# Cross-attention and expert block on eight cores: exponentials and values in two fp16 parts, denominators on TensorE

## The chip, the cores and the metric

The kernel runs on the 8 cores of one Trainium2 chip (two dies of four cores). Each core computes 2 of the 16 batch entries and no core needs another's result. The time is the device time of the slowest core in microseconds (us). Three runs of the kernel before gave 424.69, 426.39 and 427.11 us; the median is 426.39.

The engines are PE (TensorE; its weight loads are listed apart as PEld), DVE (VectorE), ACT (ScalarE), POOL (GpSimd) and SP, which issues the DMAs. Each engine works through its own queue in order and waits on semaphores.

## The reference

Per batch entry, x has 256 tokens of 128 channels and the context 1601 tokens of 128 channels. An attention block with 16 query heads and 4 key/value heads of 64 channels is followed by a mixture of 8 experts of which each token uses 2. Cut to what matters:

```python
Q = rope((layernorm(x) @ Wq) as 16 heads);  K = rope((ctx @ Wk) as 4 heads);  V = (ctx @ Wv) as 4 heads
scores = einsum('bhqd,bhkd->bhqk', Q, K) * scale + rel_pos_bias[:, |i - j|]
attn   = softmax(where(mask, scores, -1e9))
x = x + tanh(g_xattn) * (einsum('bhqk,bhkd->bhqd', attn, V) as [b, m, H*D]) @ Wo
xn = layernorm(x);  probs = softmax(xn @ gate_w.T);  top 2 experts, weights renormalised
x = x + tanh(g_ffn) * sum over the 2 experts of w * (gelu(xn @ w1 + b1) @ w2 + b2)
```

Everything is fp32 in the reference. Where the kernel uses fp16 it keeps a number as the sum of a high part (the fp16 rounding) and a low part (fp16 of the remainder), and multiplies such numbers as high x high + low x high + high x low, which is three products.

## The kernel before

**Units and steps.** The attention is done in `UNITS` = 8 units u = 0 to 7, one per batch entry and key/value head. A unit has 4 query heads x 256 queries = 1024 columns and is done in `KT` = 13 steps t = 0 to 12, one per tile of 128 keys (the last has 65). In step t PE computes the scores of tile t+1 in fp16 parts: for each half of 512 columns a product with the high parts (line 767) and one with the low parts (line 772), into one of two PSUM buffers `st0` and `st1` of two banks each. In the tiles 0 to 4 DVE adds the position bias in place (line 1074). ACT takes the exponential into a ring of four fp32 tiles `E` (`exp`, line 563). PE multiplies a tile of `E` with the values (`times_v`, line 790): two fp32 products of 64 output rows and 512 columns, one for each half of the columns, the first into partitions 0 to 63 of bank `op` and the second into partitions 64 to 127. The two together are called a group here. POOL adds the tiles of `E` up (`add`, lines 438 and 443), and once per unit PE sums that over the partitions with a matrix of ones (`denominator`, line 806) into bank `mp`. ACT then copies `op` out (line 569) and takes the reciprocal as exp(-ln) (lines 578 and 580), POOL multiplies (line 468), and PE applies Wo (`out_proj`, line 817), which DVE adds to x (line 1096).

**The work for later units, woven into the steps.** The softmax needs the row maxima of unit u+1 before that unit starts. They are computed in unit u by 32 chunks (`chunk`): PE computes scores of 128 queries and 320 or 480 keys (line 743) into one of the two banks `pa0` and `pa1` in turn, and DVE reduces them (lines 1049 and 1052). Two chunks stand in each of the steps 0 to 3, four in each of the steps 4 to 9, none in 10 to 12; in a step the chunks 0 and 1 stand between the score products, chunk 2 behind them and chunk 3 behind the group. The maxima are turned by PE (line 749) and written by a DMA into a row of the queries. The projections and the rotary embedding of the next pair of heads (`prep_round`, PE lines 696 to 698, DVE lines 1022 to 1031) stand in 8 steps of unit 0, in 7 of units 1 and 3, in 4 of units 2 and 4; the values of batch entry 1 (`values`, seven rounds) in the steps (2,9), (2,10), (2,12), (3,0), (3,1), (3,2), (3,12), the first number being the unit. Both go through the bank `mp`, as do the denominators, the turned maxima and Wo's product. A round of values is a PE product into `mp` and one ACT copy into `V` in fp32 (line 545); DVE has no part in it.

**Order.** Nothing schedules itself: each engine's order is written out by hand in its own loop over u and t. PE runs the group of tile t-1 in step t. `take(bank, ...)` makes the next writer of a PSUM bank wait for the last reader of what is in it.

**Ahead and behind.** In the first 61 us (prologue) the first keys, queries and values and the maxima of unit 0 are computed; behind the last unit come the experts (`up`, `down`, lines 853 to 882) for 58 us.

## Time and profile before

| | us |
|---|---|
| median of three runs | 426.39 |
| the profiled execution: time of the slowest core | 427.48 |
| its span, first to last instruction (core 3) | 425.7 |
| PE busy in it | 387.7 (91%) |
| DVE, POOL, ACT busy | 277.1, 279.0, 192.2 |

The profile page gives busy times over the whole span, then the span in 40 slices. Its other views are read by stage: the prologue reaches to 61.5 us, the units end at about 101, 141, 181, 223, 260, 295, 329 and 368 us, the experts fill the rest. The spans of the eight cores lie between 419.6 and 425.7 us.

### The profile page before, as it was taken

What the parts mean: (1) busy time and instruction counts of PE and PEld (TensorE: products, weight loads), DVE (VectorE), ACT (ScalarE), POOL (GpSimd) and SP (SyncE); (2) the same over time, 40 slices, a digit from 0 to 9 for tenths busy, and PEclk for the clock granted to TensorE, in tenths of its full rate; (3) what the DMA queues carried; (4) which work ended last, traced back from release to release, by engine and by line L of the source; (5) the groups of instructions that cost most, each with busy time, mean ns of one, the idle gap of its engine ahead of it and who ended that gap; (6) DMA issues with size and microseconds to landing.
All of it is one profiled execution on the core that took longest, in us unless ns stands there. A gap on an engine that the chain in (4) does not pass through costs nothing.

```text
span 425.7 us, 5887 instructions; the slowest of 8 cores (419.6 to 425.7 us)
## 1 busy us (share of the span) xinstructions
PE 387.7 (91%) x2016; PEld 176.3 (41%) x2016; DVE 277.1 (65%) x701; ACT 192.2 (45%) x265; POOL 279.0 (66%) x142
## 2 busy tenths in 40 slices
PE   0755989999999999999999999999999979889997
PEld 0433343332334333443443333223223223479996
DVE  4772969886787868386869686774774807524322
ACT  4324104434724352454326343533644566597541
POOL 8284026988999798849787977997899886120000
PEclk9985559999999999999999999999999969999999
DMA  6899700344400360304003606403201010000000
GB/s 150 236 222 221 222 0 2 73 153 115 149 2 1 78 184 4 77 0 149 0 1 80 186 2 173 148 3 102 95 2 49 0 51 1 1 2 2 14 2 12
DMA packets 13685, 31.50 MB, mean 74 GB/s; under 512 B 2084, under 2 KB 3374, under 8 KB 13656
## 3 DMA queue, kind: packets, MB, share of 16 engines
q1 hardware_dynamic: 13656, 31.14, 26.7%
q8 instruction: 16, 0.26, 0.2%
q14 instruction: 13, 0.11, 0.1%
HBM read 22.72 MB, written 0.33 MB: 54 GB/s over the span
## 4 chain that ended last, share of the span: by engine, by line
PE 73%; DVE 12%; ACT 5%; DMA 4%; issue 3%; SPq 1%; POOL 1%; DVEq 0%; ACTq 0%
PE op L790 20%; PE pa L743 10%; PE st L767 10%; PE st L772 9%; PE pa L880 6%; PE mp L696 3%; DMA ident<-in_ident 2%; DVE st L1074 2%; DMA Q<-arena 2%; PE mp L806 2%; PE mp L697 2%; PE mp L698 2%; ACT E L563 2%; DVE junk L1049 2%; PE st L743 1%
## 5 line engine op out<-in xcount | busy, mean ns | idle before, releaser
L443 POOL TENSOR_TENSOR esum<-esum,E 128x1024 f32<-128x1024 f32 (+1 forms) x83 | 195.3, 2354 | 23.8 <-ACT E L563 16.6
L563 ACT ACTIVATE E<-st 128x1024 f32<-128x1024 f32 (+1 forms) x104 | 106.2, 1022 | 167.1 <-PE st L772 94.3
L790 PE MATMUL op<-E,V 128*64 128x512 f32 (+1 forms) x416 | 111.8, 621 | 0.0
L1052 DVE TENSOR_REDUCE pm<-pa 128x1 f32<-128x481 f32 x112 | 70.3, 652 | 17.8 <-PE pa L743 17.6
L767 PE MATMUL st<-Q,K 66*128 66x512 f16 (+1 forms) x208 | 78.5, 388 | 2.1 <-ACT E L563 2.1
L772 PE MATMUL st<-Q,K 128*128 128x512 f16 (+1 forms) x208 | 79.2, 387 | 0.0
L743 PE MATMUL pa<-K,Q 65*128 65x320 f16 x224 | 75.5, 338 | 0.6 <-issue 0.2
L1049 DVE CUSTOM_DVE_ANT_0 junk<-pa,WB 128x320 f32<-128x320 f32 x112 | 54.2, 489 | 17.6 <-PE pa L743 12.3
L1074 DVE SCALAR_TENSOR_TENSOR st<-WB,anyb,st 128x512 f32<-128x512 f32 (+1 forms) x48 | 48.0, 1016 | 15.2 <-PE st L767 14.3
L743 PEld LDWEIGHTS pa<-K,Q 65*128 65x128 f16 x224 | 21.7, 97 | 67.9 <-DVE pm L1049 37.3
L767 PEld LDWEIGHTS st<-Q,K 66*128 66x128 f16 (+1 forms) x208 | 21.0, 101 | 40.9 <-ACT E L563 24.6
L790 PEld LDWEIGHTS op<-E,V 128*64 128x64 f32 (+1 forms) x416 | 21.4, 136 | 32.5 <-issue 27.6
L426 POOL TENSOR_TENSOR arena<-arena 128x256 f32<-128x256 f32 (+1 forms) x14 | 9.9, 723 | 35.1 <-DVE arena L1017 35.1
L616 ACT ACTIVATE arena<-st,b_sb 128x256 f32<-128x256 f32 x64 | 25.0, 481 | 14.7 <-PE st L698 14.7
L438 POOL TENSOR_TENSOR esum<-E 128x1024 f32<-128x1024 f32 x8 | 18.9, 2362 | 18.5 <-ACT E L563 18.5
L880 PE MATMUL pa<-arena 128*128 128x128 f32 x256 | 30.9, 275 | 0.0
L772 PEld LDWEIGHTS st<-Q,K 128*128 128x128 f16 (+1 forms) x208 | 20.4, 101 | 24.8 <-issue 5.4
L880 PEld LDWEIGHTS pa<-arena 128*128 128x128 f32 x256 | 29.7, 192 | 0.2
L1216 DVE SCALAR_TENSOR_TENSOR X<-pa,wsel,X 128x128 f32<-128x128 f32 x32 | 9.7, 346 | 25.6 <-PE pa L880 25.6
L696 PE MATMUL mp<-arena 128*128 128x256 f16 (+2 forms) x56 | 15.5, 283 | 7.0 <-ACT V L545 4.1
L696 PE MATMUL st<-xnT,arena 128*128 128x256 f16 x64 | 17.5, 273 | 1.0 <-ACT arena L616 1.0
L450 POOL TENSOR_TENSOR arena<-arena 128x1024 f16<-128x1024 f32 (+1 forms) x8 | 13.8, 1728 | 5.8 <-ACT arena L533 5.8
(156 smaller groups left out, 465.3 us busy)
## 6 DMA issues: line engine op xcount, KB each, us to landing
WB<-bias_rel SPq DMA_DIRECT2D x8, 1536.0 KB, 7.9
K<-arena SPq DMA_DIRECT2D x24, 200.1 KB, 4.6
Q<-arena SPq DMA_DIRECT2D x24, 128.0 KB, 2.4
stage<-in_w SPq DMA_DIRECT2D x4, 512.0 KB, 3.7
arena<-in_w SPq DMA_DIRECT2D x4, 512.0 KB, 6.8
arena<-in_ctxT SPq DMA_DIRECT2D x2, 512.0 KB, 8.8
arena<-in_rope_k SPq DMA_DIRECT2D x2, 512.0 KB, 9.8
stage<-in_wq SPq DMA_DIRECT2D x2, 512.0 KB, 10.3
```

The costliest lines, as they stand in the source:

```text
L443: pool.tensor_tensor(acc[0:r], acc[0:r], E[0:r, n % ERING, :], ALU.add).then_inc(s["sum_up"], 1)
L563: act.activation(E[0:r, n % ERING, :], stp[n % 2][0:r, :], ACT.Exp).then_inc(s["e_up"], 1)
L616: act.activation(hid[n % HBUF][:, c * M:(c + 1) * M], stp[n % 2][:, c * M:(c + 1) * M], ACT.Gelu, bias=b1_sb[:, e * HC + c:e * HC + c + 1] ...
L696: pe.matmul(o, ah, bh, start=True, stop=False)
L743: pe.matmul(bank[bk][:, 0:n], Q1[0:MROW + 1, g, hq * 128:(hq + 1) * 128], K1[0:MROW + 1, g, k0:k0 + n], start=True, stop=True).then_inc(s[ ...
L767: last = pe.matmul(o, K1[0:XROW + 1, g, k], Q1[0:XROW + 1, g, cols], start=first, stop=not first)
L772: last = pe.matmul(o, K2[:, g, k], Q2[:, g, cols], start=first, stop=not first)
L790: last = pe.matmul(op[hf * D:hf * D + D, :], V[0:r, b, t, g * D:(g + 1) * D], E[0:r, n % ERING, hf * 512:hf * 512 + 512], start=(t == 0), ...
L880: last = pe.matmul(bank[bk][:, j * 128:(j + 1) * 128], hid[n % HBUF][:, t], W2[:, w], start=(c == 0), stop=(c == HC - 1))
L1049: dve.tensor_tensor_reduce(junk[:, i % 2, 0:n], src, WB[v % 2][:, j, a:a + n], 1.0, -3.0e38, ALU.add, ALU.max, pm[:, hq, c:c + 1]).then_in ...
L1052: dve.tensor_reduce(pm[:, hq, c:c + 1], src, AX.X, ALU.max).then_inc(s["pa_max"], 1)
L1074: dve.scalar_tensor_tensor(p3, WB[u % 2][:, j0:j0 + nj, t * 128:t * 128 + w], anyb[:, b:b + 1], p3, ALU.mult, ALU.add).then_inc(s["bias_do ...
```

## The change

A tile of exponentials is now made in three stages. ACT writes exp(score + ln 64) in fp32 into a ring `E` of three tiles and right behind it the high fp16 part into a ring `EH` of four tiles; POOL subtracts the two and writes the low part into a ring `EL` of three. `V` holds a high and a low fp16 part for each value: ACT writes the high one, DVE (`values_low`, new) the low one, and only then is the bank free. The group of `times_v` is now ten fp16 products of 64 output rows and 512 columns: high values x high exponentials, low x high, ones x high, then, behind a wait for POOL, high values x low exponentials and ones x low, each twice for the two halves. The products with ones gather the denominators during the unit in a bank `dn` of their own, which is the former `mp`; POOL's and DVE's sums and the PE routine `denominator` are gone. A group now runs two steps behind the scores (`LAG` = 2), also at a unit's end. ACT's `attention_out` and `denominator` both move to step 1 of the following unit, ahead of that step's exponential. The products that shared `mp` (rounds of prep and values, Wo's product, turned maxima, tokens and logits) now alternate with the chunks over `pa0` and `pa1`, by a table made at the start (`ring_banks`), and stand ahead of chunk 2. DVE treats a prep round in its own step and no longer behind chunks 0 and 1 of the next. `NORM_STEP`, where POOL normalises, moves from step 6 to 4. A size of DMA scratch memory is set to 8192 bytes.

```diff
...
-SUM_UNIT = 2.0 ** -6
-ERING = 4
+ERING, HRING, LRING = 3, 4, 3
+LAG = 2
 SW = 64.0
+SUM_UNIT = 2.0 ** -6 / SW
+OUT_UNIT = SUM_UNIT / SW
...
+def ring_banks():
+
+    users = []
+    for u in range(UNITS):
+        for t in range(KT):
+            chunks = [("chunk", u + 1, i) for i in range(PA_FROM[t], PA_FROM[t + 1])] if u + 1 < UNITS else []
+            users += chunks[:2]
+            if u and t == OUT_STEP[u]:
+                users.append(("out", u - 1))
+            if (u, t) in PREP:
+                users.append(("prep", *PREP[u, t]))
+            if (u, t) in V_STEPS:
+                users.append(("values", V_STEPS[u, t]))
+            users += chunks[2:]
+            if t == MAX_STEP and u + 1 < UNITS:
+                users.append(("max", u + 1))
...
+    return {user: f"pa{i % 2}" for i, user in enumerate(users)}
...
+def side(kind, i):
+
+    if (kind, i) in RING:
+        return RING[kind, i]
+    return "op" if kind in ("weights", "biases") else "dn"
...
-        V = sb("V", [128, B, KT, HKV * D])
+        V = sb("V", [128, B, KT, 2, HKV * D], F16)
         E = sb("E", [128, ERING, UC])
-        esum = sb("esum", [128, 2, UC])
+        EH = sb("EH", [128, HRING, UC], F16)
+        EL = sb("EL", [128, LRING, UC], F16)
...
-            def add(u, t):
-
-                if t == 0 or (u == UNITS - 1 and t in DVE_SUMS):
-                    return
+            def exp_low(u, t):
+
                 n, r = KT * u + t, rows(t)
-                acc = esum[:, u % 2, :]
-                pool.wait_ge(s["e_up"], n + 1)
...
+                pool.wait_ge(s["e_hi"], n + 1)
+                if n >= LRING:
+                    pool.wait_ge(s["pv_ps"], n - LRING + 1)
+                pool.tensor_tensor(EL[0:r, n % LRING, :], E[0:r, n % ERING, :], EH[0:r, n % HRING, :], ALU.subtract)\
+                    .then_inc(s["e_lo"], 1)
...
-                act.activation(V[0:r, b, 2 * v:2 * v + n, :],
-                               bank[bk][0:r, 0:n * HKV * D].rearrange("p (t c) -> p t c", t=n), ACT.Copy,
-                               scale=1.0 / SW).then_inc(s["v_sb"], 1)
+                act.activation(V[0:r, b, 2 * v:2 * v + n, 0, :],
+                               bank[bk][0:r, 0:n * HKV * D].rearrange("p (t c) -> p t c", t=n), ACT.Copy)\
+                   .then_inc(s["v_hi"], 1)
...
                     act.wait_ge(s["st_ps"], n + 1)
+                if n == 0:
+                    act.wait_ge(s["lift_up"], 1)
                 if n >= ERING:
-
-                    act.wait_ge(s["pv_ps"], n - ERING + 1)
...
-                act.activation(E[0:r, n % ERING, :], stp[n % 2][0:r, :], ACT.Exp).then_inc(s["e_up"], 1)
+                    act.wait_ge(s["e_lo"], n - ERING + 1)
+                act.activation(E[0:r, n % ERING, :], stp[n % 2][0:r, :], ACT.Exp, bias=lift[0:r, :])\
+                   .then_inc(s["e_up"], 1)
+                act.wait_ge(s["e_up"], n + 1)
+                if n >= HRING:
+                    act.wait_ge(s["pv_ps"], n - HRING + 1)
+                act.activation(EH[0:r, n % HRING, :], E[0:r, n % ERING, :], ACT.Copy).then_inc(s["e_hi"], 1)
...
-                    if t == 0 and u:
+                    if t == LAG - 1 and u:
                         attention_out(u - 1)
+                        denominator(u - 1)
                     if t + 1 < KT:
                         exp(u, t + 1)
                     elif u + 1 < UNITS:
                         exp(u + 1, 0)
-                    if t == 4 and u:
-                        denominator(u - 1)
                     if (u, t) in HIGHS:
                         q, h = HIGHS[u, t]
                         key_high(q, h) if h < 2 else query_high(q)
...
             def times_v(u, t):
                 n, r, b, g = KT * u + t, rows(t), u // HKV, u % HKV
-                pe.wait_ge(s["e_up"], n + 1)
+                pe.wait_ge(s["e_hi"], n + 1)
                 if t == 0:
                     take("op", s["o_sb"], u + 1)
+                    take("dn", s["rden_up"], 2 * u + 1)
                     pe.wait_ge(s["v_sb"], VROUNDS * (b + 1))
+                vh, vl = (V[0:r, b, t, a, g * D:(g + 1) * D] for a in range(2))
+                high = [EH[0:r, n % HRING, hf * 512:hf * 512 + 512] for hf in range(2)]
+                low = [EL[0:r, n % LRING, hf * 512:hf * 512 + 512] for hf in range(2)]
+                first, final = t == 0, t == KT - 1
                 for hf in range(2):
-                    last = pe.matmul(op[hf * D:hf * D + D, :], V[0:r, b, t, g * D:(g + 1) * D],
-                                     E[0:r, n % ERING, hf * 512:hf * 512 + 512], start=(t == 0), stop=(t == KT - 1))
+                    pe.matmul(op[hf * D:hf * D + D, :], vh, high[hf], start=first, stop=False)
+                for hf in range(2):
+                    pe.matmul(op[hf * D:hf * D + D, :], vl, high[hf], start=False, stop=False)
+                for hf in range(2):
+                    pe.matmul(dn[hf * D:hf * D + D, :], ones_h[0:r, :], high[hf], start=first, stop=False)
+                pe.wait_ge(s["e_lo"], n + 1)
+                for hf in range(2):
+                    pe.matmul(op[hf * D:hf * D + D, :], vh, low[hf], start=False, stop=final)
+                for hf in range(2):
+                    last = pe.matmul(dn[hf * D:hf * D + D, :], ones_h[0:r, :], low[hf], start=False, stop=final)
                 last.then_inc(s["pv_ps"], 1)
 
-            def denominator(u):
...
-                last.then_inc(s["den_ps"], 1)
-
...
-                    if t == KT - 1:
-                        times_v(u, t - 1)
                     if t + 1 < KT:
                         for hf in range(2):
                             scores(u, t + 1, hf, 1)
@@ -935,33 +951,28 @@
                             scores(u, t + 1, hf, 0)
                     elif following:
                         first_scores(u + 1)
-                    if t == 4 and u:
-                        denominator(u - 1)
                     if t == OUT_STEP[u] and u:
                         out_proj(u - 1)
-                    if (u, t) in PREP and at_once(u, t):
-                        prep_round(*PREP[u, t], "mp")
-                    early = 2 if (u, t) == (0, 4) else 3
-                    for i in chunks[2:early]:
+                    if (u, t) in PREP:
+                        prep_round(*PREP[u, t], RING["prep", *PREP[u, t]])
+                    if (u, t) in V_STEPS:
+                        values(1, V_STEPS[u, t], RING["values", V_STEPS[u, t]])
+                    for i in chunks[2:3]:
                         chunk(u + 1, i)
 
-                    if KT * u + t and t < KT - 1:
-                        times_v(*last_step(u, t))
-                    for i in chunks[early:]:
+                    if KT * u + t >= LAG:
+                        times_v(*divmod(KT * u + t - LAG, KT))
+                    for i in chunks[3:]:
                         chunk(u + 1, i)
-                    if t == 10 and following:
+                    if t == MAX_STEP and following:
                         turn_maxima(u + 1)
-                    if (u, t) in PREP and not at_once(u, t):
-                        prep_round(*PREP[u, t], "mp")
-                    if (u, t) in V_STEPS:
-                        values(1, V_STEPS[u, t], "mp")
                     if u == FRONT_UNIT and t == 4:
                         turn_tokens(0)
                     if u == FRONT_UNIT and t == 6:
                         gate_logits(0)
+            times_v(UNITS - 1, KT - 2)
             up(0)
             times_v(UNITS - 1, KT - 1)
-            denominator(UNITS - 1)
...
+            def values_low(b, v, bk):
+                n, r = (2, 128) if 2 * v + 1 < KT else (1, rows(2 * v))
+                dve.wait_ge(s["v_hi"], VROUNDS * b + v + 1)
+                dve.tensor_tensor(V[0:r, b, 2 * v:2 * v + n, 1, :],
+                                  bank[bk][0:r, 0:n * HKV * D].rearrange("p (t c) -> p t c", t=n),
+                                  V[0:r, b, 2 * v:2 * v + n, 0, :], ALU.subtract).then_inc(s["v_sb"], 1)
...
+            for v in range(V_AHEAD):
+                values_low(0, v, ("dn", "op")[v % 2])
             for i in range(PA):
                 chunk(0, i)
+                if i % 8 == 7 and V_AHEAD + i // 8 < VROUNDS:
+                    values_low(0, V_AHEAD + i // 8, ("dn", "op")[(V_AHEAD + i // 8) % 2])
...
-                    before = last_step(u, t)
-                    if before in PREP and not at_once(*before):
-                        prep_round(*PREP[before], "mp")
                     if t == KT - 1 and following:
                         bias_first(u + 1, 0)
                         bias_first(u + 1, 1)
-                    if (u, t) in PREP and at_once(u, t):
-                        prep_round(*PREP[u, t], "mp")
+                    if t == OUT_STEP[u] and u:
+                        residual(u - 1)
+                    if (u, t) in PREP:
+                        prep_round(*PREP[u, t], RING["prep", *PREP[u, t]])
+                    if (u, t) in V_STEPS:
+                        values_low(1, V_STEPS[u, t], RING["values", V_STEPS[u, t]])
                     if following:
                         for i in range(PA_FROM[t] + 2, PA_FROM[t + 1]):
                             chunk(u + 1, i)
-                    if t == OUT_STEP[u] and u:
-                        residual(u - 1)
-                    if t == 9 and following:
+                    if t == MAX_STEP - 1 and following:
                         maxima(u + 1)
-                    if t == 10 and following:
+                    if t == MAX_STEP and following:
                         maxima_out(u + 1)
...
-                        if t in DVE_SUMS[1:]:
-                            last_sums(t)
...
```

On PE, one step of a unit with two chunks before. The names are those of the code: `st` the scores, `pa` a bank of the chunks, `op` the sum of values.

```order
L767 MATMUL st<-Q,K 128x512
L743 MATMUL pa<-K,Q 128x481
L772 MATMUL st<-Q,K 128x512
L767 MATMUL st<-Q,K 128x512
L743 MATMUL pa<-K,Q 128x480
L772 MATMUL st<-Q,K 128x512
L790 MATMUL op<-E,V 64x512 x2
```

The same kind of step after, from the second half of the scores on:

```order
L785 MATMUL st<-Q,K 128x512
L790 MATMUL st<-Q,K 128x512
L813 MATMUL op<-EH,V 64x512 x2
L815 MATMUL op<-EH,V 64x512 x2
L817 MATMUL dn<-EH,ones_h 64x512 x2
L820 MATMUL op<-EL,V 64x512 x2
L822 MATMUL dn<-EL,ones_h 64x512 x2
```

Two products have become ten in the same place; the scores keep theirs.

On DVE, the end of unit 2 and the start of unit 3 before (L1074 is the bias, L1049 and L1052 the chunks):

```order
L1096 SCALAR_TENSOR_TENSOR X<-mp,gates,X 128x256 [waits y_up,wo_ps]
L1074 SCALAR_TENSOR_TENSOR st1<-WB1,anyb,st1 128x512 [waits st_half]
L1074 SCALAR_TENSOR_TENSOR st1<-WB1,anyb,st1 128x512 [waits st_ps]
L1049 ISA junk,pm<-pa0,WB0 128x320 [waits pa_max,pa_ps,pm_red,wb0_in]
L1049 ISA pm 128x1
L1049 ISA junk,pm<-pa1,WB0 128x320 [waits pa_ps,pa_max]
L1049 ISA pm 128x1
L1074 SCALAR_TENSOR_TENSOR st0<-WB1,anyb,st0 128x1024 [waits st_ps]
L1052 TENSOR_REDUCE pm<-pa0 128x1 [waits pa_ps]
L1052 TENSOR_REDUCE pm<-pa1 128x1 [waits pa_ps]
L1074 SCALAR_TENSOR_TENSOR st1<-WB1,anyb,st1 128x1024 [waits st_ps]
```

And after, from the second half of the first bias on (L1092 is the bias, L1067 and L1070 the chunks, L1047 the low part of the values):

```order
L1092 SCALAR_TENSOR_TENSOR st1<-WB1,anyb,st1 128x512 [waits st_ps]
L1047 TENSOR_TENSOR V<-pa0,V 128x2x256 [waits v_hi]
L1067 ISA junk,pm<-pa1,WB0 128x320 [waits pa_max,pa_ps,pm_red,wb0_in]
L1067 ISA pm 128x1
L1067 ISA junk,pm<-pa0,WB0 128x320 [waits pa_ps,pa_max]
L1067 ISA pm 128x1
L1092 SCALAR_TENSOR_TENSOR st0<-WB1,anyb,st0 128x1024 [waits st_ps]
L1047 TENSOR_TENSOR V<-pa1,V 128x2x256 [waits v_hi]
L1070 TENSOR_REDUCE pm<-pa0 128x1 [waits pa_ps]
L1070 TENSOR_REDUCE pm<-pa1 128x1 [waits pa_ps]
L1092 SCALAR_TENSOR_TENSOR st1<-WB1,anyb,st1 128x1024 [waits st_ps]
L1047 TENSOR_TENSOR V<-pa0,V 128x2x256 [waits v_hi]
```

A subtraction that waits for ACT (`v_hi`) now stands between the bias and the next chunks in each of these steps.

On ACT at the same place before (L563 the exponential, L545 the copy of values, L569 `attention_out`):

```order
L563 ACTIVATE E<-st1 128x1024 [waits sum_up,pv_ps,bias_done]
L545 ACTIVATE V<-mp 128x512 [waits v_ps]
L569 ACTIVATE oraw<-op 128x512 [waits wo_ps,pv_ps]
L563 ACTIVATE E<-st0 128x1024 [waits sum_up,pv_ps,bias_done]
L545 ACTIVATE V<-mp 128x512 [waits v_ps]
L563 ACTIVATE E<-st1 128x1024 [waits sum_up,pv_ps,bias_done]
L545 ACTIVATE V<-mp 128x512 [waits v_ps]
```

And after (L576 the exponential, L581 its high part, L562 the high part of the values, L587 `attention_out`, L595 and L597 the denominator):

```order
L576 ACTIVATE E<-st1,lift 128x1024 [waits e_lo,bias_done]
L581 ACTIVATE EH<-E 128x1024 [waits pv_ps,e_up]
L562 ACTIVATE V<-pa0 128x2x256 [waits v_ps]
L576 ACTIVATE E<-st0,lift 128x1024 [waits e_lo,bias_done]
L581 ACTIVATE EH<-E 128x1024 [waits pv_ps,e_up]
L562 ACTIVATE V<-pa1 128x2x256 [waits v_ps]
L587 ACTIVATE oraw<-op 128x512 [waits wo_ps,pv_ps]
L595 ACTIVATE rden<-dn 128x512 [waits on_up]
L597 ACTIVATE rden<-rden 128x512 [waits rden_up]
L576 ACTIVATE E<-st1,lift 128x1024 [waits e_lo,bias_done]
L581 ACTIVATE EH<-E 128x1024 [waits pv_ps,e_up]
L562 ACTIVATE V<-pa0 128x2x256 [waits v_ps]
```

The high part of the exponentials stands ahead of the values in every step, and the denominator has come in between.

## Rows read from the trace of the kernel before

**Rows 1.** The page, parts 1 and 2: busy time, and PE's granted clock in 40 slices.
```profile
PE 387.7 (91%) x2016; PEld 176.3 (41%) x2016; DVE 277.1 (65%) x701; ACT 192.2 (45%) x265; POOL 279.0 (66%) x142
...
PEclk9985559999999999999999999999999969999999
```

**Rows 2.** Busy time by stage: PE, PEld, DVE, ACT, POOL; clock, DMA share, GB/s.
```profile
260.20:294.80 34.60, 34.20 (x151) 10.83 (x150) 23.79 (x57) 15.03 (x16) 30.68 (x14) 1.00 0.26 81
...
329.20:368.00 38.80, 35.20 (x149) 11.41 (x148) 23.11 (x43) 20.99 (x31) 25.59 (x14) 0.91 0.04 14
```

**Rows 3.** Timeline of PE in unit 5: start, duration, line. One group between scores.
```profile
266.20 0.38 PE L772 MATMUL st<-Q,K 128*128 128x512 f16 x1
...
266.51 1.08 PE L790 MATMUL op<-E,V 128*64 128x512 f32 x4
...
267.52 0.39 PE L767 MATMUL st<-Q,K 66*128 66x512 f16 x1
```

**Rows 4.** Timeline of PE at the end of unit 5: two groups in a row.
```profile
291.05 0.38 PE L772 MATMUL st<-Q,K 128*65 128x512 f16 x1
291.27 1.05 PE L817 MATMUL mp<-wo_sb,oraw 128*128 128x128 f32 x8
...
292.25 1.94 PE L790 MATMUL op<-E,V 128*64 128x512 f32 x8
...
294.12 0.60 PE L772 MATMUL st<-Q,K 128*128 128x512 f16 x2
```

**Rows 5.** Line 790 in the 0.02 us from 178.45: ns min/median/max, starts.
```profile
L790 PE MATMUL op<-E,V x4: 592/618/643, 178.0 to 178.4; 128*64 128x512 f32 x4
L790 PEld LDWEIGHTS op<-E,V x2: 137/137/137, 178.4 to 178.4; 128*64 128x64 f32 x2
```

**Rows 6.** Timeline of the weight loads ahead of that group.
```profile
177.95 0.20 PEld L790 LDWEIGHTS op<-E,V 128*64 128x64 f32 x4
```

**Rows 7.** Groups by form: count, then busy us and mean ns, then idle before.
```profile
L563 ACT ACTIVATE E<-st 128x1024 f32<-128x1024 f32 x96 | 98.1, 1023 | 160.5 <-PE st L772 87.7 <-DVE st L1074 70.3 <-POOL esum L443 1.8
...
L545 ACT ACTIVATE V<-mp 128x512 f32<-128x512 f32 x9 | 5.3, 591 | 6.6 <-PE mp L698 6.6
L580 ACT ACTIVATE rden<-rden 128x512 f32<-128x512 f32 x8 | 5.0, 630 | 0.3
...
L578 ACT ACTIVATE rden<-mp 128x512 f32<-128x512 f32 x8 | 4.8, 598 | 1.9 <-PE mp L806 1.9
...
L540 ACT ACTIVATE arena<-arena 128x1024 f16<-128x1024 f32 x4 | 4.2, 1057 | 4.7 <-POOL arena L426 2.9 <-DVE arena L1031 1.8
...
L450 POOL TENSOR_TENSOR arena<-arena 128x1024 f16<-128x1024 f32 x4 | 8.7, 2176 | 0.0
...
L1121 DVE TENSOR_TENSOR xnT<-mp,xnT 128x512 f16<-128x512 f32 x1 | 0.7, 675 | 0.0
```

**Rows 8.** Timeline of the start of unit 3.
```profile
180.68 1.42 DVE L1074 SCALAR_TENSOR_TENSOR st<-WB,anyb,st 128x512 f32<-128x512 f32 x2 [2.14 <-PE st L767]
...
182.15 0.30 PE L743 MATMUL pa<-K,Q 65*128 65x320 f16 x1
...
182.67 0.49 DVE L1049 CUSTOM_DVE_ANT_0 junk<-pa,WB 128x320 f32<-128x320 f32 x1
...
183.08 1.28 DVE L1074 SCALAR_TENSOR_TENSOR st<-WB,anyb,st 128x1024 f32<-128x1024 f32 x1
...
191.20 0.37 PE L743 MATMUL pa<-K,Q 65*128 65x480 f16 x1
```

**Rows 9.** Timeline of the prologue: maxima of unit 0 on DVE.
```profile
51.62 1.22 DVE L1052 TENSOR_REDUCE pm<-st 128x1 f32<-128x481 f32 x2
...
53.57 1.22 DVE L1052 TENSOR_REDUCE pm<-st 128x1 f32<-128x481 f32 x2
```

**Rows 10.** Timeline of the end of unit 7.
```profile
365.64 1.94 PE L806 MATMUL mp<-esum,ones 128*64 128x512 f32 x8 [0.58 <-DVE esum L1189]
...
368.25 0.63 ACT L580 ACTIVATE rden<-rden 128x512 f32<-128x512 f32 x1
```

156 lines of the change are left out of this document (64 added, 92 removed).

## Prediction, made before the changed kernel was run

> **What bounds the kernel now.** I read the page first, then the table by stage, then the timeline of a few steps. On the page PE is busy 91% of the span and no other engine more than 66% [rows 1]. By stage the reader is to see that PE fills the units almost wholly (34.2 of 34.6 us from 260 to 295), while ACT has 15.0 and DVE 23.8; only unit 7 is looser and there the granted clock fell [rows 2]. So what PE is given in a step, the step costs, unless the step waits for something else, and the other engines matter where a chain through them comes round longer than PE's work. The timeline prices PE. A group between scores runs from 266.51 to the next score product at 267.52, 1.01 us; the score product ahead began at 266.20, and such a product takes 0.22 (291.05 to 291.27), so 0.09 us pass before the group too: a group alone takes 1.10 [rows 3, 4]. Two in a row take 1.87 (292.25 to 294.12) [rows 4], so a further group costs 0.86, which is four slots of 0.215, the slot of an fp16 product of 512 columns. The remaining 0.24 us of a group that stands alone lie at its entry and exit. A record of line 790 lasts about 0.6 us and four of them overlap within 0.4 us of starts [rows 5]: the two halves, which write different output partitions, run side by side. One group is thus two products beside each other, each of four slots.
>
> **PE's part.** The ten fp16 products take five slots if each pair runs side by side as now: 5 x 0.215 = 1.08, with 0.24 at the edges 1.32 us against 1.10, so +0.215 per group. For the units 0 to 6 that is 91 groups; seven stand in steps that the chain below sets, which leaves 84 x 0.215 = +18.1 us. Before, the groups of tiles 10 and 11 stand together and share an entry and an exit; now each stands alone: 7 x 0.24 = +1.7. The denominators' product of units 1 to 6 goes, a group alone each: 6 x 1.10 = -6.6. Sum +13.2. The ends: if the edges belonged to fp32 products and not to the change of output width, each group would win up to 0.24; but Wo's fp32 product ends directly before a group and the 1.87 still holds 0.15 more than 8 slots [rows 4], so I keep them. The Trainium skill (TensorEngine Tiling (Array Packing), Key Properties) says that a change of the tiling mode drains TensorE; by that rule the edges stay whatever the number format, which agrees with these rows, and the 25 us (104 x 0.24) that fp16 groups without edges would bring are not to be had. Whether an fp16 pair runs side by side no row shows: the ends are 1.08 and ten slots, 2.15.
>
> **Loads.** Ten weight loads stand in a group instead of four. Four loads begin within 0.20 us [rows 6], 0.05 each, and two of them run while records stream [rows 5]; two per slot of 0.215 fit, so I take nothing, and 10 x 0.05 = 0.5 per group if none were hidden. The Trainium skill (TensorE: Matmul & The Clock Gate, Part 3: Packing small matmuls, row/col tiling) says that a weight load overlaps running matmuls only where it goes to another row group. All ten use the same rows, so by that rule all would be exposed and the group would take 1.8; rows 5 speak against it, and it stays a rival.
>
> **Exponentials.** A step gives ACT 1.02 for the exponential and now 1.06 for the high part, by the nearest form [rows 7], 2.08 in all; POOL's add is replaced by a subtraction of the form that took 2.18 [rows 7]. A step with two chunks takes PE 0.86 + 0.33 + 1.32 = 2.5 us, so both fit, and a group runs two steps behind, which covers the way exponential, high part, POOL (5.3 us with bias and handoffs). It does not fit at a unit's start: ACT copies `op` and makes ln and exp (0.60 + 0.60 + 0.63 [rows 7], the copy having the form of the ln) after the last group and ahead of the exponential of step 2, on which the scores of step 4 wait. I count 0.2 us a unit, 1.4, plus 2 for unit 1 (context halves on ACT and POOL) and unit 6 (weights); the ends are 0 and 1 us per unit, 0 to 8.
>
> **Values of batch entry 1, the largest term.** Before, DVE had nothing to do with them and their bank was nobody else's. Now DVE subtracts in its own queue, waiting for ACT, whose copy stands behind the exponential and high part of the same step; that exponential waits for DVE's bias; and chunk 1 of the next step waits for the bank. In the steps (3,0) and (3,2) this closes a ring: bank free, chunk 1 on PE 0.05, 0.52 until DVE takes it (182.15 to 182.67), 0.41 on DVE, bias 1.28 [rows 8], exponential 1.07, high part 1.11, values' copy 0.64, DVE's low part 0.68 of the form of line 1121 and a handoff, 0.73 [rows 7] (handoffs of 0.05 are within). That is 5.8 us for a step. In (3,1) ACT also waits for the group of the last tile, some 2.8 us into the ring, and then has 1.83 for the denominators: 2.8 + 1.83 + 1.07 + 1.11 + 0.64 + 0.73 = 8.1. It starts 3.55 (the four last terms) after the bias of tile 0. From the end of that bias to chunk 1 of step (3,3): 3.55 + 5.8 + 8.1 + 5.8 = 23.2 us. Before, the bias ended at 182.10 and that chunk began at 191.20 [rows 8], 9.1 us. So +14.1. In (3,12) the last round costs the same way once, with half the columns: +2.8. In (2,9) chunk 3 waits for the values' bank: exponential, high part, a 1.06 copy of queries and the values' copy stand ahead on ACT, +2.4. In (2,10) to (2,12) the turned maxima and Wo's product come late, +0.7. Together +20. The lower end is the 4 us that remain if the round were only paid where DVE works (7 x 0.68), the upper 26 if the other handoffs are 0.1 longer. The queue orders and the bank table are fixed in the code, so I take 20.
>
> **Smaller ones.** Prep rounds share the chunks' two banks: chunk 3 must wait for DVE's round and the next chunk 0 for chunk 2. I get 3.9 us a step against 3.67 now, which is the +0.2 counted for the longer group, and no more; the ends are 0 and 0.3 for 28 steps. In the prologue DVE reduces without a pause, four chunks in 1.95 (51.62 to 53.57) [rows 9], and three of the first seven low parts fall there, two full and one half: +1.7. Four come earlier, while chunks wait for keys and queries. In unit 3 PE will stand idle some 3 us at a time, and the clock fell to the lower of its levels in unit 7 [rows 1, 2]: +2, between 0 and 5. In unit 7 DVE's four sums and the double denominators (365.64 to 367.6 [rows 10]) go, and ACT, with 27 us for the tiles, 5 for weights and 3 beside, becomes the limit: last reciprocal in the same place against the unit's start (368.25 + 0.63 before), 0, between -3 and +5. The experts keep their 58 us.
>
> **Sum.** 13.2 + 3.4 + 20 + 1.7 + 2 + 0 = +40.3 on the profiled execution's 427.5 (span 425.7 and 1.8 around it), 467.8. The median lay 1.1 below that execution: 466.7. The terms were each counted as if the others did not cover them; I take 466.
>
> **Rivals.**
> 1. The values' ring does not close, since ACT or DVE come to their operations sooner than I think: the term is 5 and the clock does not fall. 427.5 + 13.2 + 3.4 + 5 + 1.7 - 1.1 = 450. For it speaks that before all of this was absorbed (2.9 to 3.1 us a step); against it, that each link is a queue order.
> 2. ACT and POOL fall behind in every step: 2.08 and 2.18 of 2.5, with 1.8 and 1.3 more at a unit's start, and rings of three. 0.25 us more on each of 91 steps: 490.
> 3. The loads are exposed: 0.5 on 97 groups, 514. Against it rows 5 and 6.
> 4. The change doesn't make the products cheap to run: fp16 pairs run one after the other, 1.08 more on some 97 groups: 570. Against it that the fp32 pairs overlap.
> 5. Faster: the place is the group. If its edges were fp32's, 104 x 0.24 = -25; with rival 1's 450 and without the 3.4 at the units' starts that is 422, below 426.4. It decides only where the ring is open and at least 0.22 of the 0.24 goes. Rows 4 speak against the first, the orders against the second.
>
> **Chances.** The forecast, 456 to 480: 0.64. Rival 1, 438 to 455: 0.16. Rival 2, 481 to 500: 0.08. Rival 3: 0.03. Rival 4: 0.03. Rival 5: 0.04. Unchanged: 0.02. A measurement of this kernel tells about 0.5% from no change, 2.1 us. So faster 0.04, same 0.02, slower 0.94. The range reaches into rivals 1 and 2, from 444 to 484.
>
> **What would show it.** The group from its first product to the next score: 1.2 to 1.3 us, starts of pairs 0.215 apart; 2.1 would be rival 4. Unit 3 from its first bias to chunk 1 of step 3: 23 us, DVE waiting for ACT's copy of values four times for 2 to 4 us. ACT at the edge in the steps 1 and 2 of a unit. Units 5 and 6 at 36.5 us against 34.5. Were units 2 and 3 no longer than the others by their prep, or the groups at 1.1, the prediction would be wrong.

## The result: 471.9 us against 426.4, and the profile after

Five runs of the changed kernel gave a median of 471.88 us (470.82 to 472.65, and one of 503.37), against 426.39 before: a ratio of 1.1065, with a 95% interval of 1.103 to 1.1099. The prediction was 466 us, with a range of 444 to 484 and 0.94 on slower. Some executions of any kernel here have one die or both at a lower clock and take longer, as the one of 503.37 us; the ratios leave them out, the ranges of times below contain them. The profiled execution took 471.06 us (span 469.1, core 1), 43.6 more than the profiled execution before.

This is the page of the changed kernel: busy time, PE's granted clock in 40 slices, and the costliest groups (count, busy us, mean ns, idle time before them and its releaser).

```profile
PE 409.1 (87%) x2604; PEld 198.5 (42%) x2604; DVE 292.0 (62%) x713; ACT 306.2 (65%) x369; POOL 284.7 (61%) x155
...
PEclk9996569999999999976999999999999999999999
...
L459 POOL TENSOR_TENSOR EL<-E,EH 128x1024 f16<-128x1024 f32 (+1 forms) x104 | 220.2, 2129 | 84.7 <-ACT EH L581 82.3
L576 ACT ACTIVATE E<-st,lift 128x1024 f32<-128x1024 f32 (+1 forms) x104 | 115.1, 1107 | 90.4 <-DVE st L1092 45.6
L581 ACT ACTIVATE EH<-E 128x1024 f16<-128x1024 f32 (+1 forms) x104 | 109.9, 1057 | 3.3
L760 PE MATMUL pa<-K,Q 65*128 65x320 f16 x224 | 76.6, 342 | 14.2 <-DVE V L1047 12.8
```

Against [rows 1], PE's share fell from 91% to 87% although it has more products: it waits now. One line of that is new, the last one: chunks stood 12.8 us for DVE's low part of the values. ACT's busy share rose most. The clock fell to its lower level in the middle of the span (slices at 0.7 and 0.6), where it had not fallen before.

The table by stage answers [rows 2]. The stages run from the first bias of a unit to the next; they are units 0 to 7 (the last up to the end of its last reciprocal), then the experts. Columns: length, busy time of PE, PEld, DVE, ACT, POOL, granted clock, DMA share, GB/s.

```profile
65.03:106.20 41.17, 39.08 (x234) 15.74 (x232) 31.86 (x80) 29.78 (x29) 29.73 (x16) 0.96 0.21 62
106.20:149.22 43.02, 41.10 (x266) 17.19 (x265) 31.67 (x78) 32.21 (x33) 36.17 (x19) 1.00 0.21 63
149.22:193.43 44.21, 40.97 (x260) 17.12 (x260) 30.10 (x71) 31.77 (x33) 31.89 (x17) 1.00 0.30 81
193.43:250.72 57.29, 49.04 (x290) 20.06 (x289) 33.92 (x83) 32.60 (x34) 30.86 (x16) 0.88 0.09 29
250.72:295.00 44.28, 41.48 (x251) 16.34 (x249) 29.24 (x71) 30.95 (x32) 30.76 (x16) 0.96 0.30 78
295.00:331.63 36.63, 36.10 (x224) 14.30 (x223) 24.27 (x58) 29.27 (x29) 29.75 (x16) 1.00 0.26 78
331.63:367.93 36.30, 35.97 (x224) 14.30 (x223) 24.17 (x57) 31.36 (x33) 30.19 (x16) 1.00 0.19 67
367.93:412.30 44.37, 37.10 (x249) 15.39 (x248) 26.25 (x40) 35.98 (x45) 35.24 (x20) 1.00 0.06 17
412.30:469.00 56.70, 50.88 (x448) 47.77 (x448) 17.18 (x69) 34.68 (x78) 3.58 (x3) 1.00 0.02 6
```

The stages before were 38.24, 40.11, 39.69, 42.07, 37.58, 34.66, 34.32 and 39.59 us long [rows 2 for some of them; the others are from the same view]. The differences are: ahead of unit 0 +2.4 (65.03 against 62.64), units 0 to 6 +2.9, +2.9, +4.5, **+15.2**, +6.7, +2.0, +2.0, unit 7 **+4.8**, the experts 0.0. They add up to 43.4.

The granted clock is in some of these differences, as the other cores of the same two executions show (lengths in this paragraph go from the first exponential of a unit to that of the next, in unit 7 to the end of the last reciprocal). Unit 7 of the kernel before took 38.1 us at 0.91 on the profiled core and 36.0 on the three cores that kept the full clock; unit 7 of the changed kernel took 42.9 at full clock. At equal clock unit 7 is 6.9 us longer and not 4.8. Units 0 and 4 of the changed kernel ran at 0.96 on the profiled core, 41.2 and 44.3 us long; cores at full clock took 40.4 and 42.7, so 0.8 and 1.6 us of their differences are clock.

**The group.** The timeline of PE in unit 5 (start, duration; "x2" is a pair that runs side by side) answers [rows 3]:

```profile
305.65 0.41 PE L813 MATMUL op<-EH,V 128*64 128x512 f16 x2
305.89 0.38 PE L815 MATMUL op<-EH,V 128*64 128x512 f16 x2
306.11 0.38 PE L817 MATMUL dn<-EH,ones_h 128*64 128x512 f16 x2
306.32 0.38 PE L820 MATMUL op<-EL,V 128*64 128x512 f16 x2
306.54 0.38 PE L822 MATMUL dn<-EL,ones_h 128*64 128x512 f16 x2
306.85 0.39 PE L785 MATMUL st<-Q,K 66*128 66x512 f16 x1
```

Both members of a pair begin together, the pairs are 0.22 apart, and 1.20 us pass from the first product to the next score, against 1.01 before. The ten weight loads are hidden. The last pair begins 0.31 ahead of the score instead of 0.215: an edge as before.

**The values in unit 3.** The timeline of DVE shows the four low parts of values in the steps (2,12) to (3,2), each with the wait ahead of it in brackets:

```profile
197.60 0.69 DVE L1047 TENSOR_TENSOR V<-pa,V 128x512 f16<-128x512 f32 x1 [2.76 <-ACT V L562]
...
203.33 0.69 DVE L1047 TENSOR_TENSOR V<-pa,V 128x512 f16<-128x512 f32 x1 [2.76 <-ACT V L562]
...
212.78 0.69 DVE L1047 TENSOR_TENSOR V<-pa,V 128x512 f16<-128x512 f32 x1 [6.43 <-ACT V L562]
...
218.65 0.69 DVE L1047 TENSOR_TENSOR V<-pa,V 128x512 f16<-128x512 f32 x1 [2.75 <-ACT V L562]
```

The period is 5.73, 9.45 and 5.87 us. DVE sits idle for half of the short ones and two thirds of the long one, waiting for ACT's copy of the values. In the long one the timeline of PE reads:

```profile
204.08 0.38 PE L760 MATMUL pa<-K,Q 65*128 65x480 f16 x1 [2.33 <-DVE V L1047]
...
206.03 0.64 PE L813 MATMUL op<-EH,V 65*64 65x512 f16 x2
206.46 0.63 PE L815 MATMUL op<-EH,V 65*64 65x512 f16 x2
...
207.74 0.63 PE L822 MATMUL dn<-EL,ones_h 65*64 65x512 f16 x2
```

The pairs are 0.43 apart here, twice the slot: PE, which had waited in two steps running, works at 1.2 instead of 2.4 GHz. The whole group lies inside the ring, since ACT's attention copy waits for it.

### The profile page after: what moved, and what is told of

The parts are those of the page before. It is cut to its first block, busy times and chain, and to the rows that moved or that the text cites. A ratio compares the mean times of both kernels' runs of the same rounds, so it can differ in the third digit from the quotient of the medians.

```text
span 469.1 us, 7294 instructions; the slowest of 8 cores (461.3 to 469.1 us)
## 1 busy us (share of the span) xinstructions
PE 409.1 (87%) x2604; PEld 198.5 (42%) x2604; DVE 292.0 (62%) x713; ACT 306.2 (65%) x369; POOL 284.7 (61%) x155
## 4 chain that ended last, share of the span: by engine, by line
PE 62%; ACT 11%; DVE 10%; DMA 5%; issue 5%; POOL 4%; SPq 1%; DVEq 0%; ACTq 0%; POOLq 0%
PE pa L760 10%; PE st L785 8%; PE st L790 8%; PE pa L898 5%; PE op L813 5%; ACT E L576 4%; PE op L820 4%; PE dn L822 4%; PE op L815 3%; PE dn L817 3%; POOL EL L459 3%; DMA stage<-in_wq 2%; PE pa L713 2%; DVE st L1092 2%; DMA ident<-in_ident 2%
## 5 line engine op out<-in xcount | busy, mean ns | idle before, releaser
L459 POOL TENSOR_TENSOR EL<-E,EH 128x1024 f16<-128x1024 f32 (+1 forms) x104 | 220.2, 2129 | 84.7 <-ACT EH L581 82.3
L576 ACT ACTIVATE E<-st,lift 128x1024 f32<-128x1024 f32 (+1 forms) x104 | 115.1, 1107 | 90.4 <-DVE st L1092 45.6
L581 ACT ACTIVATE EH<-E 128x1024 f16<-128x1024 f32 (+1 forms) x104 | 109.9, 1057 | 3.3
L760 PE MATMUL pa<-K,Q 65*128 65x320 f16 x224 | 76.6, 342 | 14.2 <-DVE V L1047 12.8
L1070 DVE TENSOR_REDUCE pm<-pa 128x1 f32<-128x481 f32 x112 | 70.6, 652 | 18.1 <-PE pa L760 17.7
L1067 DVE CUSTOM_DVE_ANT_0 junk<-pa,WB 128x320 f32<-128x320 f32 x112 | 54.7, 490 | 15.6 <-PE pa L760 7.0
L1092 DVE SCALAR_TENSOR_TENSOR st<-WB,anyb,st 128x512 f32<-128x512 f32 (+1 forms) x48 | 48.0, 1016 | 11.9 <-PE st L785 10.9
L813 PE MATMUL op<-EH,V 128*64 128x512 f16 (+1 forms) x208 | 42.9, 408 | 1.1 <-ACT rden L595 0.4
L820 PE MATMUL op<-EL,V 128*64 128x512 f16 (+1 forms) x208 | 40.8, 387 | 3.3 <-POOL EL L459 3.3
L822 PE MATMUL dn<-EL,ones_h 128*64 128x512 f16 (+1 forms) x208 | 40.7, 386 | 0.0
L817 PE MATMUL dn<-EH,ones_h 128*64 128x512 f16 (+1 forms) x208 | 40.7, 386 | 0.0
L815 PE MATMUL op<-EH,V 128*64 128x512 f16 (+1 forms) x208 | 40.7, 386 | 0.0
L451 POOL TENSOR_TENSOR arena<-arena 128x256 f32<-128x256 f32 (+1 forms) x14 | 9.9, 724 | 36.2 <-DVE arena L1028 36.2
L713 PE MATMUL pa<-arena 128*128 128x256 f16 (+2 forms) x63 | 19.0, 307 | 9.9 <-DVE arena L1006 8.8
```

The costliest lines, as they stand in the source:

```text
L459: pool.tensor_tensor(EL[0:r, n % LRING, :], E[0:r, n % ERING, :], EH[0:r, n % HRING, :], ALU.subtract)\
L576: act.activation(E[0:r, n % ERING, :], stp[n % 2][0:r, :], ACT.Exp, bias=lift[0:r, :])\
L581: act.activation(EH[0:r, n % HRING, :], E[0:r, n % ERING, :], ACT.Copy).then_inc(s["e_hi"], 1)
L760: pe.matmul(bank[bk][:, 0:n], Q1[0:MROW + 1, g, hq * 128:(hq + 1) * 128], K1[0:MROW + 1, g, k0:k0 + n], start=True, stop=True).then_inc(s[ ...
L813: pe.matmul(op[hf * D:hf * D + D, :], vh, high[hf], start=first, stop=False)
L820: pe.matmul(op[hf * D:hf * D + D, :], vh, low[hf], start=False, stop=final)
```

## Experiments

The runs 1 to 4 start from the changed kernel (471.9 us), 5 and 6 from the kernel before, 7 from run 3, and 8 to 12 from run 1. Unit lengths below are from the first exponential of a unit to the next; in the changed kernel they are 41.2, 43.0, 44.2, 57.3, 44.3, 36.6 and 36.3 for the units 0 to 6.

### 1. The values' copy first on ScalarE

```diff
                 for t in range(KT):
+                    if (u, t) in V_STEPS:
+                        values_out(1, V_STEPS[u, t], RING["values", V_STEPS[u, t]])
                     if t == LAG - 1 and u:
                         attention_out(u - 1)
...
-                    if (u, t) in V_STEPS:
-                        values_out(1, V_STEPS[u, t], RING["values", V_STEPS[u, t]])
```

> The changed kernel with one order changed: in the seven steps that make values of batch entry 1, ScalarE copies the values first, ahead of that step's attention copy, denominators, exponential and high part, instead of last. The changed kernel took 471.9 us, and its unit 3 57.3. Theory (the ring of handoffs: bank free, chunk, bias, exponential, high part, values' copy, low part, bank free): the two or three ScalarE operations of 1.1 us and the 1.8 us of denominators leave the ring, each of the steps (3,0) to (3,2) loses 2 to 5 us, unit 3 falls to 44 to 49 us, and the kernel to 456 to 464. Rival (the two shared banks or VectorE's added work make unit 3 long whatever the order): unit 3 stays above 54 and the time within 3 us of 471.9.

Measured: 452.56 us (451.41 to 452.85), ratio to the kernel before 1.0621 (1.0559 to 1.0683). Unit 2 took 41.6 us, unit 3 45.1 and unit 4 40.2: 2.6, 12.1 and 4.0 less. Units 1, 5 and 6 stayed. Unit 0 (0.8 less) and unit 7 (44.5 us at a clock of 0.96) differ by the clock: on cores at full clock they took 40.4 and 42.9 in both kernels. The table by stage (same columns) for units 3 and 4:

```profile
189.50:234.60 45.10, 44.05 (x291) 19.10 (x290) 34.05 (x83) 32.79 (x34) 31.42 (x16) 1.00 0.14 39
234.60:274.80 40.20, 39.73 (x251) 16.14 (x249) 29.17 (x71) 30.94 (x32) 30.70 (x16) 1.00 0.35 86
```

The engines do the same work as before the edit. Only its order on one of them changed, and 19.3 us went, with the clock back at full. The theory holds for the ring and the rival falls, though the kernel came out below the 456 to 464 that were expected. The 19.3 us hold the clock's share too: unit 3 went from 0.88 to 1.00, unit 4 from 0.96 to 1.00. The ring was less than half of the whole loss: with it open, the units 0 to 6 are still 16.7 us longer than in the kernel before.

### 2 and 3. No products with ones; then the values in their own bank

Run 2 leaves the lines 817 and 822 of `times_v` out, and ScalarE reads the attention copy where it read the sums, so the output lacks the division; run 3 takes, in addition, the values out of the two chunk banks:

```diff
 def ring_banks():
...
-            if (u, t) in V_STEPS:
-                users.append(("values", V_STEPS[u, t]))
...
 RING = ring_banks()
+RING.update({("values", v): "dn" for v in range(VROUNDS)})
```

> The changed kernel without the two products with ones in each group (three slots instead of five); ScalarE reads the attention copy in the place of the denominators' bank, so the output lacks the division by the sums. All banks as in the changed kernel. Theory (TensorE bounds the steps; a slot is 0.215 us): the group from first product to next score falls from 1.20 to 0.77 us; ScalarE (1.11 + 1.06) and GpSimd (2.1 a step) become the limit at about 2.2 us, so units 5 and 6 fall from 36.5 to 32 to 34 us, and the kernel by 20 to 30 us, to 442 to 452; unit 3 stays over 52, since its ring holds no group. Rival (ScalarE and GpSimd already bound every step): units 5 and 6 stay within 1 us of 36.5 and the kernel within 8 us of 471.9.

> As the run without the products with ones, and in addition the values of batch entry 1 go to the bank that has become free, so they share no bank with the chunks; orders on all engines are unchanged. Theory (the ring closes through the shared bank): unit 3 falls by 10 to 15 us against that run and the kernel by 11 to 17, with VectorE's low parts still there. Rival (the low part in VectorE's queue, behind ScalarE's copy, makes the delay by itself, since VectorE waits for it whatever the bank): unit 3 falls by less than 4 us, as the bias and chunks behind the waiting VectorE are late all the same.

Measured: 473.66 us (469.17 to 476.71) for run 2, no gain from two slots fewer. Run 3: 465.63 (463.11 to 482.53). The theory of each missed (442 to 452 us for run 2, and 11 to 17 us less than that run for run 3); in run 3 the rival came true for unit 3, which did not fall.

Run 2, table by stage, units 5 and 6:

```profile
291.00:329.30 38.30, 38.10 (x172) 12.70 (x171) 24.29 (x58) 29.74 (x29) 28.13 (x14) 0.78 0.25 78
329.30:362.60 33.30, 30.89 (x174) 11.31 (x173) 23.91 (x58) 30.61 (x33) 28.49 (x16) 1.00 0.18 65
```

Unit 6 ran at full clock and took 33.3 us, 3.0 less than in the changed kernel (13 x 0.43 would be 5.6). Unit 5 does the same work, without the two weight chunks that ScalarE has in unit 6, and took 38.3 at a granted clock of 0.78. The other cores of this execution show that this is the clock and not the work: where unit 5 ran at 0.95 or 0.96 (cores 2 and 6) it took 33.3 us. Over the whole span the clock was 0.89 against 0.949. So part of what the products cost is not there to be had, since other engines stop the fall (3.0 us for two slots, where TensorE's own work fell by 5.6), and the clock took the rest. Why it stayed low for longer on one core than on another wasn't separated.

Run 3 left unit 3 at 55.0 us (clock 0.84) against 54.1 in run 2 (0.91); at nearly the same clock, 0.90 on two cores of run 3, it took 53.2. The bank is not what closes the ring. DVE's timeline shows the same wait with the values in a bank of their own:

```profile
192.38 0.69 DVE L1044 TENSOR_TENSOR V<-dn,V 128x512 f16<-128x512 f32 x1 [2.75 <-ACT V L561]
...
197.84 0.69 DVE L1044 TENSOR_TENSOR V<-dn,V 128x512 f16<-128x512 f32 x1 [2.75 <-ACT V L561]
```

The period is 5.46 instead of 5.73: the bank's share is 0.27 us a step. The bank did more in unit 2, where three rounds of values stand: on cores at full clock 40.5 us against 42.9. That, and a clock that fell differently in unit 4, is what can be seen of the 8 us between run 2 (ratio 1.1086, 1.0992 to 1.1181) and run 3 (1.0913, 1.0844 to 1.0983); the rest was not separated. In unit 3 the ring closes in DVE's own queue: the low part waits for ACT's copy, which stands behind the exponential and the high part, and the exponential of the next step waits for a bias that stands behind the low part on DVE.

### 4. The group with 128 output columns

```diff
-                for hf in range(2):
-                    pe.matmul(op[hf * D:hf * D + D, :], vh, high[hf], start=first, stop=False)
+                pe.matmul(op[:, :], vh, high, start=first, stop=False)
...
```

and so for all five pairs; `vh`, `vl` and `ones_h` are 128 columns wide, `high` and `low` the first half of the queries.

> The changed kernel with the group's ten products of 64 output columns (five pairs) replaced by five of 128 columns: only the first half of the queries is computed, with values of two heads side by side, so the output is not the reference's; the five slots stay, the change of output width between the score products and the group goes. Theory (0.24 us at a group's entry and exit belong to the change of width): the group from first product to next score falls from 1.20 to about 1.08 and the gap ahead of it goes too, 0.24 in all; units 5 and 6 fall by 3 us to 33.5, the kernel by 18 to 25 us, to 447 to 454. Rival (the edges are the handoff or the change of operands, not the width): units 5 and 6 and the kernel stay within 3 us.

Measured: 464.40 us (463.55 to 467.58), ratio 1.0918 (1.0854 to 1.0982), 7.5 us less instead of 18 to 25. Timeline of PE in unit 5, from the chunk ahead of a group to the chunk behind it:

```profile
307.12 0.38 PE L760 MATMUL pa<-K,Q 65*128 65x481 f16 x1
307.34 0.38 PE L811 MATMUL op<-EH,V 128*128 128x512 f16 x1
...
308.20 0.38 PE L816 MATMUL dn<-EL,ones_h 128*128 128x512 f16 x1
308.42 0.37 PE L760 MATMUL pa<-K,Q 65*128 65x480 f16 x1
```

1.30 us, six slots. The changed kernel takes 1.51 there (308.16 to 309.67). So 0.21 us per group are the price of going to 64 columns and back, in fp16 too: the mechanism holds. Run 4 also has half as many products and loads in a group, but the starts inside it are 0.215 us apart in both kernels; what goes stands at the edges. Units 5 and 6 fell by 2.2 and 2.1 us (13 x 0.21 = 2.7), but unit 4 rose by 3.2 at a clock of 0.86 (cores at 0.96 took 43.2 to 43.6 there, 0.5 to 1.0 less than the changed kernel at that clock), and the units 0 to 3 fell by 0.5 to 2.4.

### 5 and 6. The kernel before, with its groups in pairs

```diff
-                    if KT * u + t and t < KT - 1:
-                        times_v(*last_step(u, t))
+                    if t == 0 and u:
+                        times_v(u - 1, KT - 1)
+                    elif t in (2, 4, 6, 8, 10):
+                        times_v(u, t - 2)
+                        times_v(u, t - 1)
```

Run 6 also puts the groups of tiles 10, 11 and 12 together behind the next unit's first scores.

> The kernel before with its fp32 groups issued two at a time on TensorE: those of tiles 0 and 1 together in step 2, 2 and 3 in step 4, up to 8 and 9 in step 10 (10 and 11 stood together already). Nothing else changes. Theory (0.24 us is paid at each entry into and exit from the groups' output width, so it can be shared): five entries fewer in a unit, 5 x 8 x 0.24 = 9.6 us, less what unit 7 does not give: 417 to 420 us against 426, units 5 and 6 at 33.5 us against 34.7 and 34.3. Rival (a group moved back a step frees its buffers late, and ScalarE or GpSimd wait): 424 to 432.

> As the run of the kernel before with groups in pairs, and the last three of a unit (tiles 10, 11 and 12) together behind the next unit's first scores, for the units 0 to 6. Theory: one entry fewer per unit, 7 x 0.24 = 1.7 us less than in pairs, 415 to 418. Rival (three groups in a row, 2.8 us, keep the next chunk and scores away from VectorE and ScalarE at the unit's start): 2 to 5 us more than in pairs.

Measured: 436.78 us for pairs, ratio 1.0159 (1.0086 to 1.0233), and 454.08 for pairs and triples, 1.0554 (1.0473 to 1.0635). Beside these two runs the kernel before itself took between 425.8 and 433.7 us, so the ratios are what counts, and 1.0159 alone would leave open whether pairs cost as much as 2%. The unit lengths are plainer: on cores at full clock every unit from 0 to 6 is longer than in the kernel before, by 1.1 to 2.5 us each and 11.5 together. Both expectations missed, with their rivals: 417 to 420 or at most 432 for pairs, 415 to 418 for triples, which came out 17 us above the pairs and not 2 to 5. The entry was shared as expected: a pair took 1.87 us. It still lost. In the trace of run 5, PE's idle time ahead of scores and chunks (total, times, longest) is

```profile
PE mp L696 <- DVE arena L1035: 9.0, 12, 1.1
PE st L767 <- ACT E L563: 6.2, 12, 1.3
PE pa L743 <- DVE pm L1053: 5.3, 22, 0.3
```

against 0.4, 2.1 and 0.2 us before. The largest, which stands in the units 0 to 4, is a prep round waiting for DVE to be done with the last one; the last is a chunk waiting for DVE to leave its bank. As these rows read, in a step without a group PE offers chunks and prep rounds faster than DVE frees their banks (0.49 to 0.65 us for a chunk), and the group had been the cover for that. Units 5 and 6 took 35.8 and 35.4 us. With the denominators' product, the order before enters the narrow width 13 times in a unit and the pairs 8 times; the interleaved order that pays 13 times is the cheaper one here.

### 7. Own bank and a later low part on VectorE

```diff
-                    if (u, t) in V_STEPS:
-                        values_low(1, V_STEPS[u, t], RING["values", V_STEPS[u, t]])
+                    late = divmod(KT * u + t - 1, KT)
+                    if late in V_STEPS:
+                        values_low(1, V_STEPS[late], RING["values", V_STEPS[late]])
```

> The kernel of the run with values in their own bank and without the products with ones, with one order changed on VectorE: the low part of a values round is made one step later, behind the next bias. With the own bank alone unit 3 stayed at 55.0 us. Theory (with the bank apart, the ring still closes through VectorE's own queue: low part waits for ScalarE's copy, and the next chunks and bias stand behind it): with both open unit 3 falls to 43 to 48 us, the kernel by 8 to 15 us to 451 to 458. Rival (ScalarE's work or the granted clock makes unit 3 long): unit 3 stays over 52.

Measured: 472.33 and 479.48 us in two executions, unit 3 57.5 us at a granted clock of 0.79. So the 43 to 48 us that were expected for unit 3 did not come, and the kernel did not reach the expected 451 to 458. At a clock of 0.90, on another core, it took 52.2 us, where run 3 took 53.2. The place of the wait can be read:

```profile
198.03 0.40 PE L713 MATMUL dn<-arena 128*128 128x256 f16 x1 [2.32 <-DVE V L1044]
```

With one bank for the values, PE's next values round waits for the late low part, and groups and scores stand behind it. The wait moved from DVE to PE. With one bank the run can't tell whether both openings together would do (two banks would be needed); run 1 is what shows that the ring opens.

### 8, 9 and 10. Unit 7: the bias operand and the last low parts

Run 9 drops the bias operand; run 10 has `exp_low` of unit 7's tiles 11 and 12 on VectorE; run 8 has both. All have the order of run 1.

```diff
-                act.activation(E[...], stp[n % 2][0:r, :], ACT.Exp, bias=lift[0:r, :])
+                act.activation(E[...], stp[n % 2][0:r, :], ACT.Exp)
...
+DVE_LOWS = ((UNITS - 1, KT - 2), (UNITS - 1, KT - 1))
...
+                    if (u, t) not in DVE_LOWS:
                         exp_low(u, t)
```

> The changed kernel with three repairs that keep its output: the values' copy first on ScalarE (452.6 us by itself), the exponential without its bias operand (the factor 64 on exponentials and sums is dropped), and the low parts of unit 7's tiles 11 and 12 on VectorE instead of GpSimd. Theory (unit 7 is set by ScalarE's 2.2 and GpSimd's 2.1 us a tile, GpSimd being busy without a pause for the last 20 us; the bias operand costs 1.106 - 1.023 = 0.083 us): the exponential falls to 1.02 us, unit 7 by 2 to 4 us, the kernel to 447 to 451. Rival (unit 7's end is set by TensorE or by the chain behind the last group): unit 7 and the kernel stay within 1.5 us of 452.6.

> The changed kernel with the values' copy first (452.6 us) and the exponential without its bias operand. With these and two low parts moved to VectorE it had run in 447.4 and 448.8 us. Theory (the operand costs 0.083 us an exponential, and ScalarE bounds only unit 7 and the units' starts): exponential 1.02 us, 13 x 0.083 = 1.1 us in unit 7 and 0 to 1 at the starts, so 450.5 to 451.5. Rival (GpSimd's low parts set unit 7's end, so the operand is hidden everywhere): within 0.5 us of 452.6.

> The changed kernel with the values' copy first (452.6 us) and unit 7's last two low parts on VectorE instead of GpSimd, the bias operand kept. Theory (GpSimd, busy without a pause over the last 20 us of unit 7, sets the end: the last low part came out 3.3 us after the last high part): the last group comes 2 to 3.5 us sooner, 449 to 450.6. Rival (ScalarE's chain sets the end): within 1 us of 452.6.

Measured: 450.18 us for run 9 and 450.19 for run 10, both 1.0585 (1.0553 to 1.0616) times the kernel before. Run 1 had 1.0621 (1.0559 to 1.0683), so by the times neither is told apart from it. The four runs of run 8 lay between 447.41 and 481.85 us, the two lowest at 447.41 and 448.77, which gives no ratio. The profiles say more. From the first exponential of unit 7 to the end of its last reciprocal, at full clock, the changed kernel and run 1 took 42.9 us, run 9 42.1, run 10 42.5, run 8 41.7. That is 1.2 for run 8, where 2 to 4 were expected, and 0.8 for run 9, where it was 1.1. The exponential fell as expected, from 1106 to 1017 ns:

```profile
L574 ACT ACTIVATE E<-st 128x1024 f32<-128x1024 f32 (+1 forms) x104 | 105.8, 1017 | 78.4 <-PE st L788 46.2
```

Run 10 gave 0.4 us instead of 2 to 3.5. The low part takes DVE 1.22 us where it takes POOL 2.1, but DVE came to the first of the two only at 386.05 and to the second at 388.21, behind its router operations, of which three took 1.05 to 2.05 us apiece (see the last section); ACT's high part of the last tile had ended at 386.42.

### 11 and 12. A sixth pair, four pairs

```diff
+                for hf in range(2):
+                    last = pe.matmul(op[hf * D:hf * D + D, :], vl, low[hf], start=False, stop=final)
```

is run 11; run 12 leaves line 822 out.

> The changed kernel with the values' copy first (452.6 us) and a sixth pair in each group: values' low part times exponentials' low part, which changes the output only in its last digits. Theory (with the ring open, TensorE bounds the units 0 to 6 and a pair costs a slot of 0.215 us): units 5 and 6 rise by 13 x 0.215 = 2.8 us, the kernel by about 0.215 x 91 = 19.6, to 470 to 473. Rival (other engines bound many steps): less than 10 us more.

> The changed kernel with the values' copy first (452.6 us) and without the product of ones with the low parts, so the sums are those of the high parts: four pairs in each group instead of five. Theory (a slot is 0.215 us in both directions): units 5 and 6 fall by 2.8 us and the kernel to 433 to 436. Rival (VectorE's release of the chunk banks, at 2.3 us and more a step, and ScalarE and GpSimd at 2.2 stop the fall, and TensorE's pauses bring the granted clock down, as in the run without any product with ones): units 5 and 6 fall by 1 to 2 us where the clock holds, and the kernel stays above 440.

Measured, beside run 1's 452.56 us (1.0621): 465.97 us (465.20 to 466.65), 1.0964 (1.0933 to 1.0996), for six pairs, and 446.40 (442.43 to 449.98), 1.0468 (1.0407 to 1.0529), for four. That is 13.4 us more, where 17 to 20 were expected and the rival had less than 10, and 6.2 less, where 17 to 20 were expected and the rival said above 440. By units 0 to 6, on cores at full clock, one slot more costs 1.3, 1.5, 1.8, 1.7, 1.7, 2.6 and 2.6 us, 13.3 in all; one slot fewer gives back 1.1, 0.5, 0.2, 1.3, 0.7, 2.2 and 2.2, 8.1 in all. A slot in all 13 groups of a unit is 2.8. In the units 5 and 6 TensorE is nearly the bound on both sides of five pairs. In the units 0 to 4 it is not: with four pairs PE waits elsewhere. In the units 1 and 2 of run 12, which are 4.1 us longer than in the kernel before although a group has as few slots as there, PE's idle time (total, times, longest) is

```profile
PE pa L760 <- DVE arena L1040: 2.3, 10, 0.3
PE st L785 <- ACT E L576: 1.4, 3, 0.6
PE st L785 <- DMA Q<-mT: 1.3, 1, 1.3
PE pa L713 <- POOL arena L479: 1.1, 1, 1.1
PE op L813 <- ACT rden L595: 1.1, 2, 0.6
```

against 1.2 us in all before. The first row is a chunk waiting for a prep round to leave the bank that they now share (26 times and 6.1 us over the whole span); in the kernel before the two had separate banks and no such wait. The others are scores waiting for ScalarE's exponential, scores waiting for the DMA that writes the maxima, a prep round waiting for GpSimd's low part of the context, and a unit's first group waiting for ScalarE's reciprocals.

## Why the prediction came out, step by step

| step | predicted | what the runs showed |
|---|---|---|
| prologue | +1.7 | +2.4 |
| groups, units 0 to 6 | +13.2, of it 1.94 in unit 5 and in unit 6 | +1.97 and +1.98 in units 5 and 6; in units 0 to 4 only a part is TensorE's |
| values' ring, and the clock in unit 3 | +20 and +2 | units 2 to 4 +26.4, less 5.8 for their groups: +20.6; 19.3 taken back by one order (run 1) |
| starts of units | +3.4 | none in units 5 and 6; about 1 beyond the groups in unit 1, and in unit 3 of run 1 |
| unit 7 | 0 | +4.8; at equal clock +6.9 |
| experts | 0 | 0.0 |
| sum | +40.3 | +43.4 |

The forecast lay 6 us from the median, and part of that closeness is luck. The units 0 to 6 were counted 2.4 us too long in sum (38.6 against 36.2), unit 7 at equal clock 6.9 too short, and the lower clock in unit 7 of the kernel before, for which the sum has no term, hid 2.1 of that.

**The group** came out by its parts: five slots of 0.22, edges kept, loads hidden, pairs side by side, 1.20 us to the next score. Rivals 3 (exposed loads) and 4 (pairs in series) fell with these rows, and rival 5 with run 4: the edge goes with the column width and stays with fp16. The rule of the Trainium skill that I had weighed (TensorEngine Tiling (Array Packing), Key Properties: a change of tiling mode drains TensorE) agrees with run 4, at 0.21 us for the way in and out. The other (TensorE: Matmul & The Clock Gate, Part 3: Packing small matmuls, row/col tiling: loads overlap only across row groups) does not agree with the rows of the group, which leave no room for ten loads between the starts.

**The step "what PE is given in a step, the step costs"** failed as a cause for units 0 to 4. I had multiplied 0.215 by 84 groups. Runs 11 and 12 put a slot at 0.20 us a group upward and 0.17 downward in units 5 and 6, but at 0.10 to 0.14 upward in units 0 to 4, and at 0.1 or less downward. These units did get longer, by 2.2 us (unit 0, at full clock), 2.9 (unit 1) and more, so the sum came out near the forecast's. But with one pair fewer, unit 1 still takes 42.5 us against 40.1 before and unit 2 41.5 against 39.7. The rest goes with the five waits listed under run 12. The largest of them, the banks shared with prep rounds, I had put at nothing; the one for the context's low part stands in the changed kernel too (1.1 us in unit 1), where I had counted 2 for it. Rival 2 named ScalarE and GpSimd rightly as a bound of some steps, but its price, 0.25 us on each of 91 steps and 490 us in all, did not come. How the rest divides in the changed kernel itself, with five pairs, stays open; no run took one of these waits away alone.

**The ring of the values** had nearly the right size and the wrong last link. I predicted 5.8 us for the steps (3,0) and (3,2): 5.73 and 5.87. For (3,1) I predicted 8.1 (the six terms add up to 8.2) and it was 9.45, as the clock fell inside the ring. The last group took 2.28 us there (206.03 to 208.31) instead of 1.20, and six values products were 0.21 apart instead of 0.11; together that is 1.7, so without the clock the step would have been 7.8 by this estimate. From the end of the first bias (194.84) to the chunk that I named, 24.6 us passed; I had 23.2 [rows 8 for the 9.1 before]. DVE waited for the copy four times, 2.75 to 6.4 us, where I had 2 to 4. But the prediction let the shared bank close the ring, and run 3 shows that DVE's queue closes it alone, the bank adding 0.27 a step. Rival 1 (the ring stays open, 450 us) is what run 1 made of it: 452.6. The clock cost time in unit 4 as well, 1.6 us on the profiled core, which I had not looked for.

**Unit 7** was the largest mis-sized term, 0 against 4.8, or 6.9 at equal clock. I had counted ACT's 35 us (36.0 measured) and put the last reciprocal where it was. This left out what waits for ACT and POOL: in unit 7 PE stood idle 3.3 us for POOL's low parts and 2.8 for ACT's exponentials, where before, at full clock, it had stood 0.5 us for exponentials and 0.8 for DVE's sums. And it left out what stands behind the last high part. POOL (start, duration):

```profile
389.56 8.40 POOL L459 TENSOR_TENSOR EL<-E,EH 128x1024 f16<-128x1024 f32 x4
...
399.62 4.22 POOL L459 TENSOR_TENSOR EL<-E,EH 128x1024 f16<-128x1024 f32 x2
...
405.09 4.20 POOL L459 TENSOR_TENSOR EL<-E,EH 128x1024 f16<-128x1024 f32 x2
```

and PE and ACT:

```profile
407.26 0.41 PE L820 MATMUL op<-EL,V 128*64 128x512 f16 x2 [2.09 <-POOL EL L459]
...
407.81 0.28 PE L713 MATMUL st<-xnT,arena 128*128 128x256 f16 x1
...
409.23 0.41 PE L813 MATMUL op<-EH,V 65*64 65x512 f16 x2
...
410.54 0.60 ACT L587 ACTIVATE oraw<-op 128x512 f32<-128x512 f32 x1 [4.56 <-PE dn L822]
```

The low products of the group of tile 11 wait 2.1 us for POOL. Behind it come the first expert's products (1.4 us), which had cost nothing before, as PE still waited for DVE's sums behind them (0.58 us on the profiled core [rows 10]), then the last group (1.3), then ACT, which has waited 4.56 us. Runs 9 and 10 took 0.8 and 0.4 us off unit 7, run 8 with both 1.2, so neither ACT's exponentials nor the engine of the last low parts is the whole of it. That PE's order at the end (expert products ahead of the last group) makes up the rest is argued from these rows and wasn't tried.

**The prologue** was 0.7 short. Three of the low parts fall behind chunks there, as I had counted them, and the rest was there before the maxima began: ScalarE's copy of the second half of the query weights, which waits for its load, started at 34.35 us instead of 32.44. The start of unit 0 differs among the eight cores of one execution by 4.6 us before and 6.8 after, so 0.7 is no more than that scatter. **The starts of units** were counted at 2 us for units 1 and 6 each; unit 6 shows nothing beyond its groups, as the work that I stacked there fell into ScalarE's idle time.

## What to carry to other kernels

When an edit puts an operation into an in-order queue that waits for another engine, write down what stands behind it on its own engine and what stands ahead of its partner on the other. Here moving one 0.6 us copy ahead of an exponential, in seven steps, was worth 19 us, a separate PSUM bank 0.3 us a step in unit 3 and 2.4 us in unit 2. A term worked out as "slots on the busiest engine" should be tried in both directions: the busiest engine at 87 to 91% was nearly the bound in two units of seven, and in the others a slot was worth between a tenth of its length or less and two thirds. Work that looks like pure cost on the busiest engine can be the cover for another's: taken out of a step it made the kernel slower (run 5), taken out of the kernel it went with a lower clock (run 2). And before a difference of two profiled cores is explained, look at the granted clock of the same stage on the other cores: it held 2.1 us of unit 7 here.

## What the chip showed that I had not expected

- A bias operand read from SBUF makes ScalarE's exponential of 128x1024 take 1106 ns against 1017 without it (run 1 and run 9), 0.089 us each. The Trainium skill (ScalarE: Activation LUTs, What ACT_TABLE_LOAD costs) puts a pointer operand at about 93 ns, which agrees; I had priced the exponential at 1.02.
- Less work for TensorE did not mean less time: without the products with ones the granted clock was 0.89 instead of 0.949 over the span and 0.78 in unit 5, and the time stayed (473.7 against 471.9 us).
- VectorE's TENSOR_TENSOR and TENSOR_SCALAR on 128x16 elements in SBUF take 0.16 to 0.24 us while POOL is idle, but up to 2.05 beside POOL's subtractions; its TENSOR_REDUCE from 128x16 takes 0.17 us in both cases. DVE at the end of unit 7 of the changed kernel:

```profile
401.82 2.05 DVE L1169 TENSOR_TENSOR wsel<-wsel,iota_r 128x16 f32<-128x16 f32 x1
...
407.27 2.05 DVE L1185 TENSOR_TENSOR ga<-ga,pr 128x16 f32<-128x16 f32 x1
409.36 0.17 DVE L1167 TENSOR_REDUCE r<-ga 128x2 f32<-128x16 f32 x1
409.56 0.17 DVE L1168 TENSOR_TENSOR gb<-ga,r 128x16 f32<-128x16 f32 x1
```

The long TENSOR_TENSOR that began at 407.27 ends at 409.32; POOL's last subtraction had ended at 409.29, and every one of the next operations is short.
